# Ternary b1 as four 32-row products in four PSUM banks, and the spike output bias added to x by POOL

### What does this kernel compute?

```python
# spike attention, on the layer-normed x
q = spike_fn(x @ Wq.T + bq, th_q)
k = spike_fn(x @ Wk.T + bk, th_k)
v = x @ Wv.T + bv
weights = jax.nn.sigmoid(scores * inv_sqrt_d)          # 16 heads of 8
out = jnp.einsum('bhnm,bmhd->bnhd', weights, v).reshape(B, N, C)
return out @ Wo.T + bo                                 # added to x

# ternary feed-forward, on the layer-normed x; 128 -> 512 -> 128, used twice
Wq1, Wq2 = _quantize(W1), _quantize(W2)
h = jax.nn.relu(jnp.einsum('bsd,fd->bsf', x, Wq1) + b1)
return jnp.einsum('bsf,df->bsd', h, Wq2) + b2          # added to x
```

### What does the change do?

The ternary b1 now lies in 128 columns, where rows 32f and 32f+1 hold the high and low part of chunk f and the other rows are zero. Four products of 32 rows each, one for each chunk's bank, are issued together by `biases(k + 1)` behind `down(k)` and ahead of the wait for `xl`. In the spike stage the bias product on PE is gone; POOL adds `bo` to `x` of a sample once it has been normalised, and DVE's add also waits for that.

```diff
-BIASES = {"bo": 2, "b_out": 4}
+BIASES = {"b_out": 4}
...
-        self.b1 = keep("b1", [P, F_HID], F32R)
+        self.b1 = keep("b1", [P, P], F32R)
...
-        b1_high = sb("b1_high", [P, F_HID], F32R)
+        b1_high = sb("b1_high", [P, P], F32R)
...
-            pool.tensor_copy(core.ones128[:, :], core.col("ones"))
...
             pool.memset(vp[:, :, :, :, :], 0.0).then_inc(zeroed, 1)
+            for s in range(B):
+                pool.wait_ge(normed, s + 1)
+                x = core.x[:, s].rearrange("p h c -> p (h c)")
+                pool.tensor_tensor(x, x, core.col("bo"), ALU.add).then_inc(biased, 1)
...
             def add(s):
                 reach(dve, y_ps, s + 1)
+                dve.wait_ge(biased, s + 1)
                 core.add(dve, s, front[:, 0:2 * C]).then_inc(added, 1)
...
             def project(s):
                 reach(pe, o_sb, s + 1)
                 reach(pe, v_sb, min(s + 2, B))
-                pe.matmul(front[:, 0:2 * C], core.ones128[:, :], core.bias("bo"), start=True, stop=False,
-                          skip_group_check=True)
                 for half in range(2):
                     last = pe.matmul(front[:, half * C:(half + 1) * C], oT[:, s % 2, half * P:(half + 1) * P],
-                                     core.col("WoT"), start=False, stop=(half == 1), skip_group_check=True)
+                                     core.col("WoT"), start=True, stop=True)
                 last.then_inc(y_ps, 1)
...
+            def biases(k):
+                wait_done(pe, hl_ok, k * CHUNKS)
+                for f in range(CHUNKS):
+                    rows = slice(32 * f, 32 * f + 32)
+                    pe.matmul(hidden[f], core.b1[rows, :], core.ones_row[rows, :], start=True, stop=False)
+
             def up(k, chunks):
                 pe.wait_ge(xl_ok, done(k + 1))
                 for f in chunks:
                     w1 = core.w1q[:, f * P:(f + 1) * P]
-                    wait_done(pe, hl_ok, (k - 1) * CHUNKS + f + 1)
-                    pe.matmul(hidden[f], core.b1[:, f * P:(f + 1) * P], core.ones_row[:, :], start=True, stop=False)
                     pe.matmul(hidden[f], w1, xr[:, :], start=False, stop=False)
                     pe.matmul(hidden[f], w1, xl[:, :], start=False, stop=True).then_inc(h_ps, 1)
...
             def step(k, first, left):
                 down(k)
                 if left:
+                    biases(k + 1)
                     up(k + 1, range(2))
                 turn_y(k)
...
+            biases(0)
             turn_x(0)
             up(0, range(CHUNKS))
...
+    put("bo", np.tile(i["L0_attn_a_bo"][None, :], (P, 2)))
...
-    put("b1", np.tile(i["L1_ffn_b1"][None, :], (2, 1)))
-    put("minus_low", np.array([[0.0], [-1.0]]))
+    first, second = (np.arange(P) % 32 == n for n in range(2))
+    put("b1", np.where((first | second)[:, None], i["L1_ffn_b1"].reshape(CHUNKS, P).repeat(32, 0), 0.0))
+    put("minus_low", np.where(second, -1.0, 0.0)[:, None])
```

More of the change, by code:

```diff
@@ L86, in __init__ @@
         self.w2q = keep("w2q", [P, CHUNKS * C], F32R)
-        self.b1 = keep("b1", [P, F_HID], F32R)
+        self.b1 = keep("b1", [P, P], F32R)
         self.ones_row = keep("ones_row", [P, F_HID], F32R)
-        self.ones128, self.windows_of = keep("ones128", [P, P], F32R), keep("windows_of", [P, P], F32R)
+        self.windows_of = keep("windows_of", [P, P], F32R)
         self.biases = keep("biases", [P, sum(BIASES.values()) * C], F32R)
@@ L533, in spike_attention @@
             sem(n) for n in ("normed", "xT_ps", "xT_sb", "qk_ps", "spiked", "v_ps", "v_sb", "o_sb", "y_ps", "added"))
+        biased = sem("biased")
         masked, scored, sigmoided, weighed = sem("masked"), sem("scored"), sem("sigmoided"), sem("weighed")
@@ L2192, in lay_out @@
     put("bv", np.tile(i["L0_attn_a_bv"][None, :], (P, 1)))
+    put("bo", np.tile(i["L0_attn_a_bo"][None, :], (P, 2)))
     put("biases", np.concatenate([np.tile(v[None, :], (2, n)) for v, n in zip(
-        (i["L0_attn_a_bo"], i["L0_attn_b_b_out"]), BIASES.values())], 1))
+        (i["L0_attn_b_b_out"],), BIASES.values())], 1))
     put("WoT", i["L0_attn_a_Wo"].T)
```

### What did one profiled run look like?

One profiled execution on the slowest core, in us unless ns is written; L12 is line 12 of the kernel. 1 busy time (PEld: TensorE's weight loads), 2 busy tenths in 40 slices (PEclk: granted clock), 3 DMA queues, 4 the chain that ended last, 5 costly groups with the idle time before them and its releaser, 6 DMA issues. The chain is left out here.

```text
span 2003.1 us, 42930 instructions
## 1 busy us (share of the span) xinstructions
PE 1635.8 (82%) x16609; PEld 1117.7 (56%) x16609; DVE 1495.8 (75%) x3304; ACT 1156.8 (58%) x2041; POOL 255.7 (13%) x393
## 2 busy tenths in 40 slices
PE   3999997677777888857777566887979999999698
PEld 2444443455554665635555455446756777777576
DVE  6555455999995888879999677457764888888765
ACT  2888886556653232136666498225854555655387
POOL 1000000000002333300000011540011222222100
PEclk9999998899997999969999799998987999999899
DMA  5000000000000000001111300990000000000011
GB/s 191 2 2 2 2 2 1 1 1 1 1 1 1 1 1 1 1 0 43 32 32 37 100 1 1 299 302 1 0 0 2 3 3 3 3 3 3 2 37 47
DMA packets 60232, 58.28 MB, mean 29 GB/s; under 512 B 1936, under 2 KB 59536, under 8 KB 59664
## 3 DMA queue, kind: packets, MB, share of 16 engines
q1 hardware_dynamic: 60048, 55.72, 8.7%
HBM read 46.93 MB, written 8.78 MB: 28 GB/s over the span
## 5 line engine op out<-in xcount | busy, mean ns | idle before, releaser
L636 ACT ACTIVATE spike_w<-banks 128x1024 f32<-128x1024 f32 x256 | 244.6, 1025 | 46.6 <-PE banks L671 45.6
L1946 ACT ACTIVATE gqa_pr<-banks 128x768 f32<-128x768 f32 x128 | 104.1, 813 | 82.9 <-PE banks L2077 82.9
L1018 PE MATMUL banks<-wguT,fp_xqT 128*128 128x352 f32 x256 | 124.1, 573 | 25.9 <-ACT fp_xqT L957 22.0
L685 PE MATMUL banks<-spike_w,spike_vp 128*32 128x256 f32 x2048 | 137.9, 387 | 3.1 <-ACT spike_w L636 1.4
L1673 DVE SCALAR_TENSOR_TENSOR ternary_hl<-banks,ternary_hr 128x512 fp32r<-128x512 f32 x128 | 86.1, 691 | 63.4 <-ACT ternary_hr L1716 63.1
L1847 POOL TENSOR_TENSOR gqa_pr<-gqa_pr 128x256 f32<-128x256 f32 x128 | 92.9, 726 | 299.0 <-ACT gqa_pr L1946 299.0
L1874 DVE RECIPROCAL gqa_total<-gqa_total 128x128 f32<-128x128 f32 x128 | 120.0, 942 | 1.5 <-ACT gqa_total L1952 1.5
L155 DVE BATCH_NORM_STATS2 st<-x 128x6 f32<-128x128 f32 (+1 forms) x512 | 110.0, 280 | 10.4 <-DMA x<-scratch 5.8
L1859 DVE TENSOR_REDUCE gqa_nmx<-banks 128x2 f32<-128x256 f32 x128 | 52.3, 409 | 79.7 <-PE banks L2066 79.7
L1019 PE MATMUL banks<-wguT,fp_xqT 128*128 128x352 f32 x256 | 111.4, 521 | 0.0
L1029 PE MATMUL banks<-weights,fp_hq 128*128 128x128 f32 (+1 forms) x384 | 56.6, 286 | 62.7 <-DVE fp_hq L864 48.0
(11 more groups left out here) (270 smaller groups left out, 4449.8 us busy)
## 6 DMA issues: line engine op xcount, KB each, us to landing
hyena_toep<-filters SPq DMA_DIRECT2D x64, 512.0 KB, 8.8
x<-in_x SPq DMA_DIRECT2D x4, 1024.0 KB, 13.2
scratch<-x SPq DMA_DIRECT2D x16, 256.0 KB, 2.1
x<-scratch SPq DMA_DIRECT2D x16, 256.0 KB, 2.7
out<-x SPq DMA_DIRECT2D x16, 256.0 KB, 2.3
weights<-in_wf SPq DMA_DIRECT2D x1, 1551.0 KB, 8.1
raw_weights<-in_wr SPq DMA_DIRECT2D x1, 1187.5 KB, 13.3
raw_weights<-in_wr SPq DMA_DIRECT2D x1, 1120.0 KB, 14.5
```

Of the source, the lines that this page charges most:

```text
L636: act.activation(w[:, u % RING, 2 * half:2 * half + 2, :, :].rearrange("p g m n -> p (g m n)"), banks_of(u, half).rearrange("p a n -> p (a ...
L685: last = pe.matmul(outs[32 * g:32 * g + 32, :], vp[:, s % 2, mh, UNITS * g + j, :], w[:, u % RING, g, mh, :], start=(j == 0 and mh == 0), ...
L1018: pe.matmul(gate[:, half, :], xT_half, core.wguT[:, 0:FFN], start=True, stop=True)
L1946: act.activation(pr[:, n % 2, u, :, 0:ROW], Y2, ACT.Exp).then_inc(expd, 1)
```

### How fast was the old version?

| | |
|---|---|
| median of 3 runs (lowest to highest) | 2004.48 us (1998.7 to 2009.61) |
| the profiled execution: its time, its span | 2004.86 us, 2003.1 us |
| busy: PE, DVE, ACT, POOL | 1635.8, 1495.8, 1156.8, 255.7 us |
| spike sigmoids on ACT (L636), 256 of them | 244.6 us busy, 46.6 us idle before them, 45.6 us of it until PE's L671 |
| ternary b1 products (L1755), 128 of them | 58.2 us busy, 11.9 us idle before them, until DVE's L1666 |
| spike bo products (L693), 32 of them | 12.3 us busy |
| mean granted clock, 1385 to 1512 us (first ternary) and 1878 to 2003 us (second) | 0.89 and 0.92 |

### What was predicted before the run?

It took a PE, ACT, PE loop to bound the spike stage and an xl, PE, ACT, DVE loop the ternary stages, with ACT becoming the limit; 2004.5 - 7 (spike) - 17 (ternary) - 1 (loading) = 1980 us, range 1968 to 1992.

### What happened to the run time?

The kernel now needs 1.1% less time.

With the change the kernel takes 1982.58 us (median of 4 runs, 1979.57 to 1983.07), against 2004.33 us before (4 runs): the ratio is 0.9889, with a 95% interval of 0.986 to 0.9917, so it is 1.1% faster, clear of the noise. The profiled execution has a span of 1980.6 us, 22.5 us less than before.

| stretch | before, us | after, us | difference |
|---|---|---|---|
| loading | 40.9 | 39.9 | -1.0 |
| spike | 295.1 | 290.4 | -4.7 |
| first FP4 | 274.4 | 276.3 | +1.9 |
| second FP4 | 276.2 | 282.5 | +6.3 |
| first ternary | 110.7 | 98.8 | -11.9 |

A forecast was written before the change was run, and what follows sets the result against it.

The forecast's parts named there:

- The ternary loop and its products: Ternary stages: loop from xl through PE, ACT and DVE takes 6.09 us; moving the b1 products out removes 0.92 us.
- the hole in which PE waits for DVE's `xl`: Ternary step: PE's idle time before xl lands, 0.32 us by the row, was to hide the four 32-row products.
- the case in which the products follow one another: Ternary stages: four products one after another take 0.92 us and overrun the hole; gain about 0.35 us a step, 11 us.
- One 512-column pass, 0.23 us: Ternary stages: the four 32-row b1 products side by side should take about one 512-column pass, 0.23 us.
- ACT becomes the limit, so 0.55 us a step, 17 us: Ternary stages: ACT has only 0.80 us idle a step, so 0.55 us a step counted over 31 steps, 17 us.
- 0.22 us a sample in the spike stage, 7 us: Spike stage: without PE's bias product between oT and the first WoT product, 32 samples each come 0.22 us sooner.
- POOL's adds of the bias: Spike stage: POOL's add needs only the norm, done two samples ahead of DVE's add, so never the last wait.
- That the spike gain reaches the end: Whole kernel: the spike stage's 7 us was subtracted in full from the total time of 2004.5 us.
- The clock: Ternary stages: denser PE could lose the clock one more stretch each, about 14 us, giving 2008 us; slower had chance 0.02.
- Loading, under 1 us: Loading: shorter b1 and bias passes on DVE save under 1 us, counted as 1 in the sum.

### Why was the prediction right in its time, and where its steps were not?

I forecast 1980 us (1968 to 1992) and the kernel takes 1982.58 us, 0.9889 of before. The main cause is what was forecast: the ternary b1 products left the loop of the ternary stages. With the ternary part alone the kernel takes 1978.52 us (ratio 0.9857), and the two stages fall from 110.7 and 109.5 us to 98.8 and 97.3. That the total came within 3 us is luck, as three errors in the sum cancelled: it had 17 us for the ternary stages, 7 for the spike stage and 1 for loading, together 25, and in the profiles these gave 24.2, 4.7 and 1.0, while the FP4 stages, for which the sum had nothing, took 8.2 us more (the other stages gave 0.8; together 22.5).

- **The ternary loop and its products, right in kind.** I said that the four 32-row b1 products would run side by side and fit into the hole in which PE waits for DVE's `xl` (the low part of the next step's operand). They do: a step fell from 6.09 to 5.30 us. With the same four on the same 32 rows, one behind the other, the next product came 1.11 us after the first of them, and the step was 5.90 us. With the four side by side but behind the wait, the step was 5.82 us. So either half alone brings 0.19 or 0.27 us of the 0.79. For the case in which the products follow one another I had said 0.35 us a step and 11 us; it was 0.19 us, and 5.6 us over the two stages.
- **"One 512-column pass, 0.23 us": too low.** When PE has just waited, the four take 0.44 us. It made no odds where the hole hid them. The 0.32 us of idle time that I took for the hole was too small as well: before, the last product ahead of it started at 1936.96 and the next at 1937.68, 0.72 us later, where products of this size follow each other at 0.23 us. The rule in the Trainium skill, "TensorE: Matmul & The Clock Gate", section "Why this matters for your kernels", is that products on distinct 32-row groups run concurrently, with 3.07 times measured for four of 512 columns. The runs here agree in kind: with the start behind a wait in both numbers, it is 1.11 / 0.44 = 2.5 times.
- **"ACT becomes the limit, so 0.55 us a step, 17 us": wrong limit, and the term that was mis-sized.** The stages gave 24.2 us and the step 0.79 us. I took ACT's two visible waits, 0.26 + 0.54 us a step, as all its slack, and took 0.55 of these 0.80 us without a row for that step. But a group of two `hr` that lasted 1.29 us before lasts 1.08 us now, so another 0.21 us was hidden in each group. ACT is not the limit: it still waits 0.17 + 0.27 us in a step, and is busy for 4.86 of 5.30 us. The loop now closes over DVE's run behind the first `hr`: four `hl`, `x` and `xl`, 3.75 us busy, plus one wait of 1.55 us for the first `hr`, which together are the 5.30 us. Before it was 3.88 us busy and two waits, 1.77 and 0.45 us, together 6.10. The same sum holds in both variants: 3.76 + 2.13 = 5.89 us with the four on the same rows (the step is 5.90), and 3.75 + 2.07 = 5.82 us with the four behind the wait.
- **"0.22 us a sample in the spike stage, 7 us": 0.12 us and 4.7 us** (3.8 us with the spike part alone). The bias product had stood first behind the wait for `oT`, and so had paid for the start there. Once it was gone, the four projection products (WoT) stood 0.64 us ahead of the weighing of the values, not 0.53. With the bias product kept but issued ahead of that wait, they took 0.56 us. POOL's adds of the bias cost nothing, as forecast: after the change no engine waits for them, and the kernel with the bias product ahead of the wait has no such adds and the same 8.70 us a sample.
- **That the spike gain reaches the end: it did not.** With the spike part alone the kernel takes 2005.29 us, ratio 1.0011 (0.9989 to 1.0033), though its spike stage is 3.8 us shorter; its first FP4 stage took 278.7 us, against 274.4 before. The full change (1982.58 us) is no faster than its ternary part alone (1978.52 us).
- **The clock: named as a risk, in the wrong stages.** I feared for the ternary stages. The 0.89 and 0.92 that I started from were means over stretches that reach into neighbouring stages; over the stages' own cuts the granted clock was 0.95 and 0.94 before, and is 0.93 and 0.94 after. It was the FP4 stages, with unchanged code, that took 8.2 us more in the profiled execution. There PE is busy for about 195 of 275 us and the granted clock falls again and again. In the profiles of the kernel before and of six variants, the first FP4 stage took 269.4 to 278.7 us, 9 us apart, where 21 runs of the whole kernel before are 14 us apart (1998.98 to 2013.1 us). The 6.3 us that the second FP4 stage took more came with neither part of the change alone: it was 266.6 us with the ternary part and 266.5 us with the spike part, counted from its first product, against 266.5 before and 272.8 with both. That stays open.
- **Loading, under 1 us: 1.0 us.**

Does the shorter spike stage cause the loss in the first FP4 stage? The runs support it in part and do not settle it. With 4.4 us of pure padding behind the shortened spike stage, the kernel took 2003.55 us, no longer than without the padding (2005.29), and its first FP4 stage took 270.2 us instead of 278.7. But a short spike stage does not always lose: with the bias product kept and issued ahead of the wait, the spike stage was just as short (291.3 us), the first FP4 stage took 272.0 us, and the kernel 2001.06 us, ratio 0.9978 (0.9961 to 0.9994). Nor does the start alone fix it: two kernels with nearly the same spike stage (294.2 and 294.6 us) had 269.4 and 277.9 us, and the padded one starts its first FP4 stage at 336.2 us, where the kernel before, at 336.0 us, needs 274.4. So a gain of a few us ahead of that stage may reach the end or not. What decides it stays open.

### What carries over to other kernels?

Products that use few rows (here 32 of 128) and go to several banks are worth gathering side by side, and worth most in a hole where PE waits for an operand: here the place alone gave a quarter and the sharing alone a third of what both gave. Before sizing such a gain by the next engine's idle time, add up its busy time over one whole step and follow the run of the engine that has to finish (here DVE, from the first `hr` to `xl`). Removing a product that stood first behind a wait returned less than its spacing here (0.12 of 0.22 us), as its successor inherited the start; and a saving of a quarter of a per cent ahead of a stage in which the granted clock keeps falling needs many runs before it can be called one: ten runs of the kernel with the spike part alone lay between 2004.2 and 2016.24 us.

### What did the runs show of the hardware?

The granted clock in the first FP4 stage falls to half for stretches. In the kernel before it is halved from 338 to 348 us and back in the next 10 us; PE had no product at all from 336 to 341 us, while the stage's first norms ran. With the spike part alone the same stretch comes 4 us earlier, as the stage does (331.7 us, not 336.0). Windows of the kernel before, then of the one with the spike part alone:

```profile
336.00:341.00 5.00, 0.00 (x0) 0.00 (x0) 2.04 (x5) 2.76 (x6) 0.00 (x0) 0.72 0.00 0
...
338.00:348.00 10.00, 4.24 (x10) 2.59 (x11) 6.19 (x26) 4.56 (x8) 0.00 (x0) 0.51 0.00 0
348.00:358.00 10.00, 3.85 (x12) 1.94 (x10) 7.69 (x15) 3.91 (x6) 0.00 (x0) 0.98 0.00 0
```

```profile
334.00:344.00 10.00, 4.55 (x10) 2.90 (x11) 5.88 (x26) 4.56 (x8) 0.00 (x0) 0.51 0.00 0
344.00:354.00 10.00, 3.68 (x11) 1.71 (x9) 7.86 (x15) 3.91 (x6) 0.00 (x0) 0.98 0.00 0
```

But the stage's course does not fix the stretch. With the four b1 products side by side but behind the wait, the stage starts at 335.0 us after an unchanged spike stage, and the clock stays halved much longer:

```profile
340.00:365.00 25.00, 14.89 (x29) 8.04 (x30) 17.02 (x43) 10.43 (x18) 0.00 (x0) 0.50 0.00 0
```

That is the execution whose first FP4 stage took 277.9 us. A granted clock of 0.50 is the lower of the engine's two levels, 1.2 GHz of 2.4 GHz. The Trainium skill's page "TensorE: Matmul & The Clock Gate", section "What's actually happening", names these two; the windows here agree, as far as they are not mixtures of both. The kernel before and the one with the spike part alone have the same first stretch, and yet their first FP4 stages differ by 4.3 us in length (274.4 and 278.7 us), so they part later on.
